# The setup stage merged into the first attention, with a counter for each load and a new order for the first group

## The edit

The setup stage is gone. Its loads and arithmetic stand in the first attention, each load with a counter of its own; the raw weights lie in buffers that the feed-forward weights use later. Group 0 takes its pieces in the order keys, rows, queries, values, and VectorE instead of GpSimd makes its lowest parts. Its keys and queries are stored ahead of the read-backs. The selector rows come by DMA instead of ScalarE. The loads of the feed-forward weights move from ahead of batch 0 to batch 1, their scales from batches 0, 6, 10 to 3, 6, 10, and their quantisation begins at batch 4 instead of 1. Context buffers are refilled once they are split (`c_low`), not after the value products.

```diff
-def stage_setup0(nc, ap, dram, keep, x_first, c_first):
...
+    FIRST_ORDER = (K0, K1, X0, X1, Q0, Q1, V0, V1)
+    kind = lambda j: (j // PIECES, FIRST_ORDER[j] if j < PIECES else j % PIECES)
+    place_of = lambda g, i: PIECES * g + (i if g else FIRST_ORDER.index(i))
...
-        W_SCALES, W_START, W_STEPS = (0, 6, 10), 1, 4 * 4 * len(w_names)
+        W_SCALES, W_START, W_STEPS = (3, 6, 10), 4, 4 * 4 * len(w_names)
...
-            return sum(3 if n % G > 1 else 1 for n in range(W_START, t))
+            return sum(3 if n % G else 2 for n in range(W_START, t))
...
+        def wait_lowest(eng, g, n):
+
+            if g == 0:
+                eng.wait_ge(lo_first, n + 1)
+            elif g > 0:
+                eng.wait_ge(lo_ready, 2 * (g - 1) + n + 1)
...
-                        wait_from_one(sp, piece_mm, PIECES * (g - 2) + V1 + 1)
+                        wait_from_one(sp, c_low, g - 1)
...
                     if i == X1 and g < NG:
+                        wait_lowest(sp, g, 0)
+                        store_parts("k0", kp, g, k_stored)
                         load_c(g + 2)
...
+                sp.dma_start(x[0][:, :, :], ap["x"][0:G, :, :].rearrange("b q d -> q b d")).then_inc(x_here, 16)
+                sp.dma_start(keep["ident"][:, :], ap["ident"]).then_inc(ident_here, 16)
+                load_weight(sp, "wq")
+                sp.dma_start(keep["bq"][:, :], ap["bq"]).then_inc(b_here["bq"], 16)
+                sp.dma_start(keep["mask"][:, :], ap["mask"]).then_inc(mask_here, 16)
                 load_c(1)
                 load_x(1)
-                sp.dma_start(dram["line"], keep["line"][:, :]).then_inc(line_stored, 16)
+                wait_lowest(sp, 0, 0)
+                store_parts("k0", kp, 0, k_stored)
                 sp.wait_ge(mask_neg, 1)
                 sp.dma_start(dram["mask_row"][:, :], pads[:, :]).then_inc(mask_stored, 16)
-                for g in range(2, XSLOTS):
-                    load_x(g)
+                for u in range(2):
+                    sp.dma_start(ks[u][STACK:ROWS, :, :].bitcast(U16), ap["select_bits"]).then_inc(select_here, 16)
+                wait_lowest(sp, 0, 1)
+                store_parts("q0", qp, 0, q_stored)
+                load_parts("k0", ks, K_ORDER, 0, k_stored, ks_loaded)
+                load_x(2)
+                load_c(2)
+                load_parts("q0", qs, Q_ORDER, 0, q_stored, qs_loaded)
                 sp.wait_ge(pads_built, 2 * SLOTS)
                 sp.wait_ge(mask_stored, 16)
                 for t in range(SLOTS - 1):
                     load_pads(t)
+                load_weight(sp, "wo")
...
+                sp.dma_start(gate_in[:, 0:2], ap["g_xattn"].rearrange("(a n) -> a n", a=1).to_broadcast([128, 2])).then_inc(gates_here, 16)
...
+                load_x(3)
                 for j in range(AHEAD):
                     piece(j)
-                for n in w_names:
-                    sp.dma_start(w4["q"][n][:, :], ap[n]).then_inc(w_loaded, 16)
...
                 for t in range(B + 2):
                     if t + SLOTS - 1 < B:
                         load_pads(t + SLOTS - 1)
+                    if t == 1:
+                        sp.wait_ge(line_ready, 1)
+                        sp.dma_start(dram["line"], keep["line"][:, :]).then_inc(line_stored, 16)
+                        sp.wait_ge(w_split, 4)
+                        sp.wait_ge(built, BUILT)
+                        for n in w_names:
+                            sp.dma_start(w4["q"][n][:, :], ap[n]).then_inc(w_loaded, 16)
...
+                for h in range(C):
+                    act.dma_start(c_first[:, h, :, :], ap["ctxT"][h * 128:(h + 1) * 128, 0:G, 0:T]).then_inc(c_here, 16)
+                load_weight(act, "wk")
...
+                act.wait_ge(c_here, 16 * C)
                 nc.scalar.copy(c_parts[0], c_first[:, :, :, :].rearrange("p c b n -> p c (b n)")).then_inc(c_high, 1)
-                select(0, slice(0, H))
+                weight_high("wk")
+                weight_high("wq")
...
+                def lowest(parts, rest, n):
+                    dve.wait_ge(mid_ready, n + 1)
+                    dve.tensor_tensor(parts[0][:, 2, :, :], rest[:, :, :], parts[0][:, 1, :, :], ALU.subtract)\
+                        .then_inc(lo_first, 1)
```

More of the change, by code:

```diff
@@ L241, in stage_attn0 @@
     NPIECES = OWN_FIRST + OWN_PIECES * OWN
-    BY_ACT = lambda j: W_FIRST <= j < OWN_FIRST or j < W_FIRST and j % PIECES in (X0, X1)
+    BY_ACT = lambda j: W_FIRST <= j < OWN_FIRST or j < W_FIRST and kind(j)[1] in (X0, X1)
     TAIL = S - 2 * KC
@@ L292, in stage_attn0 @@
         blank = sem("blank")
+        x_here, c_here, ident_here, mask_here, tables_here, select_here, gates_here, line_here = [sem(n) for n in (
+            "x_here", "c_here", "ident_here", "mask_here", "tables_here", "select_here", "gates_here", "line_here")]
+        b_here = {b: sem(b + "_here") for b in ("bk", "bq", "bv", "bo")}
+        w_here = {w: sem(w + "_here") for w in ("wk", "wq", "wv", "wo")}
+        w_round, w_split, built, pool_built, gated, scaled_bq, line_mm, line_ready, lo_first = [sem(n) for n in (
+            "w_round", "w_split", "built", "pool_built", "gated", "scaled_bq", "line_mm", "line", "lo_first")]
+        thirds = lambda t, n: t[:, n * C * D:(n + 1) * C * D].rearrange("p (c n) -> p c n", c=C)
+        spare = w4["q"]["w_up"]
+        raw = {w: thirds(w4["q"]["w_down"], n) for n, w in enumerate(("wk", "wq", "wv"))}
+        raw["wo"] = thirds(spare, 0)
+        edge = C * D
+        causal = spare[0:T + 1, edge:edge + 2 * T].rearrange("p (a n) -> p a n", a=2)
+        io = spare[0:T + 1, edge + 2 * T:edge + 3 * T]
+        gate_in = spare[:, edge + 3 * T:edge + 3 * T + 4]
+        rel = spare[0:32, edge + 3 * T + 4:edge + 3 * T + 4 + H]
+        onehot = spare[0:32, edge + 3 * T + 4 + H:edge + 3 * T + 4 + H + LINE]
+        TABLES, BUILT = 3, 4
         mask_eq, mask_neg, mask_stored = sem("mask_eq"), sem("mask_neg"), sem("mask_stored")
@@ L313, in wait_emptied @@
                 return
-            g, i = divmod(j, PIECES)
+            g, i = kind(j)
             if j < W_FIRST and i in (X0, X1):
@@ L344, in own_view, with load_weight @@
             return tile[:, :, :, :].rearrange("p c g n -> p c (g n)")[:, :, 0:S]
+        def load_weight(eng, w):
+            eng.dma_start(raw[w], ap[w].rearrange("(c p) n -> p c n", p=128)).then_inc(w_here[w], 16)
         with nc.Block() as block:
@@ L376, in load_own @@
                     if n < OWN:
-                        sp.wait_ge(piece_mm, PIECES * (NG - 2 + n) + V1 + 1 if n < 2 else OWN_FIRST + OWN_PIECES * (n - 1))
+                        if n < 2:
+                            sp.wait_ge(c_low, NG - 1 + n)
+                        else:
+                            sp.wait_ge(piece_mm, OWN_FIRST + OWN_PIECES * (n - 1))
                         for h in range(C):
@@ L389, in store_own_k @@
                 def store_own_k(n):
-                    sp.wait_ge(lo_ready, 2 * NG + n + 1)
+                    sp.wait_ge(lo_ready, 2 * (NG - 1) + n + 1)
                     for a in range(PARTS):
@@ L406, in piece @@
                         return
+                    if g == 0:
+                        return
                     if i == X1 and g < NG:
+                        wait_lowest(sp, g, 0)
+                        store_parts("k0", kp, g, k_stored)
                         load_c(g + 2)
@@ L410, in piece @@
                         load_own(g - NG + 2)
-                    if i == X1 and g < NG:
-                        sp.wait_ge(lo_ready, 2 * g + 1)
-                        store_parts("k0", kp, g, k_stored)
                     if i == Q1 and g < NG:
                         load_parts("k0", ks, K_ORDER, g, k_stored, ks_loaded)
-                    if i == K1 + 1 and g > 0:
-                        sp.wait_ge(lo_ready, 2 * g)
+                    if i == K1 + 1 and g > 1:
+                        wait_lowest(sp, g - 1, 1)
                         store_parts("q0", qp, g - 1, q_stored)
-                    if i == K1 + 2 and g > 0:
+                    if i == K1 + 2 and g > 1:
                         load_parts("q0", qs, Q_ORDER, g - 1, q_stored, qs_loaded)
@@ L451, in _ @@
                     load_pads(t)
+                load_weight(sp, "wo")
+                sp.dma_start(keep["bo"][:, :], ap["bo"].rearrange("(a n) -> a n", a=1).to_broadcast([T, D]))\
+                    .then_inc(b_here["bo"], 16)
+                sp.dma_start(gate_in[:, 0:2], ap["g_xattn"].rearrange("(a n) -> a n", a=1).to_broadcast([128, 2])).then_inc(gates_here, 16)
+                sp.dma_start(gate_in[:, 2:4], ap["g_ffn"].rearrange("(a n) -> a n", a=1).to_broadcast([128, 2])).then_inc(gates_here, 16)
+                sp.dma_start(rel, ap["rel_bias"]).then_inc(line_here, 16)
+                sp.dma_start(onehot, ap["onehot"]).then_inc(line_here, 16)
+                sp.dma_start(keep["select"][STACK:STACK + 2 * HALF, :], ap["select"]).then_inc(select_here, 16)
```

(150 more changed lines are left out.)

## The computation

```python
x = x + tanh(g_xattn[0]) * L0_xattn(layernorm(x), ctx, ctx, Wq, bq, Wk, bk, Wv, bv, Wo, bo, mask)  # causal
x = x + tanh(g_ffn[0])   * L0_ffn(layernorm(x))    # scales over the whole tensor
x = x + tanh(g_xattn[1]) * L1_xattn(layernorm(x), ctx, wq, wk, wv, wo, rel_bias)
x = x + tanh(g_ffn[1])   * (layernorm(x) @ sign(weight).T)
return x      # x: 32 x 100 x 256, ctx: 32 x 361 x 256, 16 heads of 16
```

## Baseline

| what | before |
|---|---|
| median time | 712.36 us |
| profiled execution | 715.38 us, span 712.5 us on core 3 |
| first product of TensorE | 25.32 us |
| first score | 64.90 us |
| TensorE busy, 60 to 100 us | 24.51 of 40 us, granted clock 0.73 |
| TensorE busy, 100 to 140 us | 36.67 of 40 us, granted clock 1.00 |

### One profiled run, no edit

How to read it: one execution, slowest core, us unless ns; L and a number is a source line. 1 busy time by engine, 2 the same in 40 slices (tenths; PEclk the granted TensorE clock), 3 DMA queues, 4 the chain that set the end, 5 groups by cost and what they waited for, 6 DMA issues and landing times. The chain is left out here.

```text
span 712.5 us, 13466 instructions; the slowest of 8 cores (699.4 to 712.5 us)
## 1 busy us (share of the span) xinstructions
PE 499.8 (70%) x4835; PEld 427.2 (60%) x4835; DVE 481.9 (68%) x1088; ACT 433.9 (61%) x751; POOL 231.7 (33%) x253
## 2 busy tenths in 40 slices
PE   0463789898999999889838999976300056439884
PEld 0462678787878888767628999866200056126662
DVE  0543378888878887656455764999999943437872
ACT  1731678777778788856614655986948534237551
POOL 0240256575665667122210003524017602300000
PEclk9976889999999999999977999996755566557997
DMA  5377966766676857514424000000000075896100
GB/s 130 96 151 153 252 122 156 159 142 139 140 147 147 165 118 168 122 34 97 98 55 162 0 1 1 0 1 0 0 0 0 0 165 117 146 173 131 48 8 12
DMA packets 61429, 66.88 MB, mean 94 GB/s; under 512 B 28832, under 2 KB 58677, under 8 KB 59445
## 3 DMA queue, kind: packets, MB, share of 16 engines
q1 hardware_dynamic: 57789, 62.32, 40.6%
q10 hardware_dynamic: 3576, 3.71, 2.1%
HBM read 48.06 MB, written 17.96 MB: 93 GB/s over the span
## 5 line engine op out<-in xcount | busy, mean ns | idle before, releaser
L875 DVE TENSOR_REDUCE b_S<-b_S 100x8 f32<-100x800 f32 x64 | 63.6, 994 | 31.8 <-PE b_S L537 31.8
L713 ACT CAST b_qs<-b_ST 16x400 bf16<-16x400 f32 x128 | 56.0, 483 | 42.4 <-PE b_ST L562 41.4
L722 ACT ACTIVATE b_p<-b_ST 100x400 f32<-100x400 f32 x128 | 57.4, 500 | 8.8 <-PE b_ST L537 7.8
L996 POOL TENSOR_TENSOR b_rstd<-b_ve,neg_half 100x1 f32<-100x1 f32 x32 | 17.8, 557 | 119.7 <-DVE b_ve L906 119.7
L534 PE MATMUL b_S<-b_pad_rhs,ones_ident 101*100 101x400 bf16 x128 | 44.5, 348 | 11.8 <-issue 11.8
L537 PEld LDWEIGHTS b_S<-b_ks,b_qs 96*100 96x100 bf16 x512 | 44.0, 131 | 6.5
L1739 DVE CUSTOM_DVE_ANT_0 h_biased<-h_S,h_bias 100x361 f32<-100x361 f32 x64 | 32.4, 528 | 21.2 <-PE h_S L1462 14.8
L537 PEld LDWEIGHTS b_ST<-b_qs,b_ks 112*100 112x100 bf16 x512 | 42.5, 127 | 6.1
L537 PE MATMUL b_S<-b_ks,b_qs 96*100 96x100 bf16 x512 | 46.1, 214 | 0.0
L76 PE MATMUL c_P<-ident,part 128*128 128x128 f32 x5 | 1.9, 423 | 62.7 <-DVE part L1293 37.3
L71 PE MATMUL c_P<-c_xhigh,c_w_up_high 128*128 128x400 f32 x96 | 36.3, 378 | 13.2 <-ACT up L1131 13.2
(11 more groups left out here) (336 smaller groups left out, 1791.1 us busy)
## 6 DMA issues: line engine op xcount, KB each, us to landing
b_qs<-scratch_q SPq DMA_DIRECT2D x16, 400.0 KB, 7.9
scratch_k<-b_kp SPq DMA_DIRECT2D x8, 600.0 KB, 5.3
b_ks<-scratch_k SPq DMA_DIRECT2D x8, 600.0 KB, 7.0
scratch_q<-b_qp SPq DMA_DIRECT2D x8, 600.0 KB, 4.3
b_ks<-scratch_k SPq DMA_DIRECT2D x8, 400.0 KB, 8.4
b_qs<-scratch_q SPq DMA_DIRECT2D x16, 200.0 KB, 5.2
scratch_xn1T<-xnT SPq DMA_DIRECT2D x28, 100.0 KB
up<-scratch_xn1T SPq DMA_DIRECT2D x7, 400.0 KB, 8.5
```

The lines of the kernel that those rows point to most:

```text
L713: nc.scalar.copy(qs[t // G % 2][STACK:ROWS, HALF * h + 4 * b:HALF * h + 4 * b + 4, t % G * T:(t % G + 1) * T], ST[(4 * t + 2 * h) % len(ST ...
L722: nc.scalar.activation(p[r][:, :, :].rearrange("p j n -> p (j n)"), ST[n % len(ST)][0:T, 0:4 * T], ACT.Exp).then_inc(p_ready, 1)
L875: dve.tensor_reduce(top.rearrange("p (a j) -> p a j", a=2), SC[:, :, 0:4 * T].rearrange("p a (j n) -> p a j n", n=T), AX_X, ALU.max)\
L996: pool.tensor_tensor(rstd[:, :], ve[:, :], keep["neg_half"][0:T, 0:1], ALU.pow).then_inc(pow1, 1)
```

## Expected

Transfers were taken to bound the kernel before 100 us, TensorE from 100 to 300 us. First product 14 us earlier, 8 us less to the first score, nothing net after: 712.4 - 22 is 690 us, range 680 to 700.

## Measured

The edit cost 0.61% of the run time.

The changed kernel takes 717.79 us (median of 5 runs, 716.04 to 742.60) against 712.94 us (median of 5 runs, 711.31 to 714.80). The ratio is 1.0061, with a 95% interval of 1.0031 to 1.0090; it leaves out the execution of 742.60 us, in which one die was granted a lower clock.

A forecast was written before the change was run, and what follows sets the result against it.

The forecast's parts named there:

- nothing net: First attention: the wait leaving the first batch and the second group's queries, queued behind weights, gates and pads, cancel.
- the wait that leaves the first batches: First batch: VectorE's 6.40 us wait for the feed-forward weights, and a 1.75 us reduction, leave it.
- the first product at about 11 us: Start of the kernel: first product at about 11 us instead of 25.32, 14 us earlier, all on the path.
- 8 us less from the first product to the first score: Before the first score: 8 us saved of 39.6 us, putting that score at about 43 us, 22 us earlier.
- the forecast of 14 us: Group 0's queries: stored about 14 us after the first product instead of 24.5.
- what the loads ahead of the read-back would take back: Between query store and read-back: selector, context and row loads take back some of the earlier store, leaving 8 us.
- The strongest way to a slower kernel: Fifth batch starts late from late queries and weights, and quantisation delays batches: some 718 us; chance of slower 0.04.
- denser quantisation: First attention: quantisation, begun three batches later and denser on GpSimd, delays batches; part of the some 718 us case.
- the expected 22 us: Whole kernel: the first score comes 22 us earlier, taken off 712.4 us; later stages only shift.

## Review

### Why the prediction was wrong

The forecast was 690 us; the kernel takes 717.79 us against 712.94.

**Main cause: the second group's queries were stored behind the feed-forward weights.** With the five weight loads, 2.8 MB, issued ahead of it, the store of these queries took 10.7 us to land on core 1; TensorE then stood idle for 7.75 us ahead of batch 4, the first batch that reads them. With the loads issued behind the store and the read-back, the store landed in 3.4 us, the idle time was gone, and the kernel took 705.30 us, a ratio of 0.9873 to the old kernel instead of 1.0061. A control that kept the loads in place and only took the weight scales later gave 1.0027, so the place of the loads makes 11 us. The Trainium skill's page "DMA: Bandwidth & Descriptors", section "Queues, rings and completion order", says that each DMA engine takes the descriptors of a ring in order; the trace agrees, with the five loads landing one behind the other from 82.6 to 89.3 us and the store last, at 91.2 us.

**The step that failed most: "nothing net" for this against the wait that leaves the first batches.** VectorE's wait for the feed-forward weights did leave: on core 1 the maxima that open batches 0 and 3 are 24.7 us apart, 31.1 before. I saw that the store would queue behind the weights, set the two at the same price, and counted only the lateness. Three costs came in its place. The idle time takes back all of that saving by batch 4, 39.6 us behind batch 0 on the mean of the cores and 38.2 before. Then the next three batches take 30.8 us instead of 25.8. About 1.4 us of this stands behind the idle time, where TensorE ran at the lower level of its clock (0.50 from 102 to 104 us on core 1, 1.00 from 108): with the weight scale out of the way the three batches took 27.7 us with the loads ahead of the store and 26.3 with the loads behind it. About 3.2 us more (30.8 against 27.7) is the weight scale, which I had counted as gone from the first batch and which had come to stand ahead of batch 5. On five cores a second slow stretch of the clock followed it, and the three batches took 31.6 to 32.6 us; on the other three they took 28.7 to 29.0. From batch 0 to batch 7 the sum is 6.4 us lost where I had zero.

**The second step that failed: "the first product at about 11 us".** The mechanism was right: loads of its own were all that the product needed. I gave no time to the issue of loads. ScalarE issues eight ahead of its own work, and the last two held it for 6.88 and 6.68 us on core 1, so the product came at 20.63 us on average. With three of the eight moved to SyncE it came at 12.47, the kernel took 710.94 us, and the ratio fell from 1.0061 to 0.9951. The old trace had a sign that an issue can take microseconds, a gate load of 1 KB at 4.02 us on core 3, but these two loads took 0.63 and 0.46 us there; no run tells what made them long.

**The third: 8 us less from the first product to the first score.** Up to the store of the queries the forecast of 14 us was good: 13.0 us on the mean of the cores, 24.7 before. The term that was mis-sized is what the loads ahead of the read-back would take back. I left 2.5 us for it; the first score came 20.8 us after the read-back was issued, 9.6 before, which is 11 us more. So the score stands 39.4 us behind the first product and stood 38.8 before. On core 1 the transfers were in use all the time from 40 to 60 us (a share of 1.04 at 175 GB/s), and the score ended its wait on pads issued by 48.5 us. With the third group's loads put behind the read-back the score came 15.2 us after it, so these 800 KB make about half of the loss; but VectorE then waited for that group's rows and context, the first maximum came only 1.3 us earlier, and the kernel took 716.29 us. What makes the other half stays open.

**What was right.** The strongest way to a slower kernel that I named, late queries of the second group at some 718 us, is what happened, though not as I put it: batch 4 still starts 2.5 us earlier than before, and the loss shows behind it. That 718 lies so near the measured 717.79 is luck, for the late first product and the late first score are in the measured time and were not in mine. The other half of that way, denser quantisation, is open: from batch 7 to the last maximum the stage takes 214.5 us instead of 213.3, and 214.3 to 215.0 in all five variants that were run; no run tells what makes this 1.2 us.

**The sum.** First product 4.5 us earlier, 0.6 lost up to batch 0, 6.4 lost up to batch 7, 1.2 lost up to the last maximum: 3.7 us later. The ratio of 1.0061 is 4.3 us of 713. With both the weights behind the queries and the three loads on SyncE the kernel took 697.06 us, a ratio of 0.9762 or 17 us less than the old one. That is not far from the expected 22 us, but not by their sum: the first product came 12.7 us earlier (14 forecast), the way from it to the first maximum took 1.0 us longer (8 less forecast), batch 0 to batch 4 took 6.4 us less (nothing net forecast), and the rest of the stage took 2.1 us more.

### What to carry to other kernels

When a bulk load is moved out of one wait, look for what stands behind it in the same queue, and when that is needed: a store whose read-back is on the path goes ahead of bytes that are needed batches later. Count the issue of a load as work of the engine that issues it, and leave long lists to an engine that has nothing to compute. Arithmetic that leaves one wait has to stand somewhere: find the batch that it then delays. Price an idle gap of TensorE with the slower products behind it, not by its length alone.

### What the runs showed of the hardware

- The time to issue a load is not fixed by the load. ScalarE's first six issues took 0.5 to 1.2 us each; the seventh and eighth, the ones-and-identity table and the value bias, took 4.8 to 7.0 and 5.8 to 7.7 us over the eight cores. On SyncE in the old kernel the same two took 0.63 and 0.46 us on core 3; moved to SyncE in the new one, behind nine other loads, 4.40 and 3.88 us on core 1. What sets the time, no run separates. The Trainium skill's page "DMA: Bandwidth & Descriptors", section "Issuing engines are not separate DMA queues", calls the time to initiate a transfer usually small beside the transfer; at this place the measurement differs, and 7.8 us of the kernel hung on it.
- After an idle gap of 5.3 to 8.7 us ahead of batch 4 the same product took 0.54 to 0.55 us instead of 0.34 on all eight cores. On core 1 it was at 0.34 again by 106.73 us. The mean clock of the 20 us from 100 us on does not follow the length of that gap: 0.76 after 5.72 us on core 6, 0.86 after 8.73 us on core 7. What parts the cores is the second slow stretch behind the weight scale, which five of them had; when the scale stood one batch later, none had it.
